# Spreading the experts' combine weights over the partitions: one-hot matmuls into PSUM in place of a DRAM round trip

### Which function is being tuned?

```python
h2 = rmsnorm(X, norm2_w).reshape(B * S, d)
logits = h2 @ router_w
probs = jax.nn.softmax(logits, axis=-1)
topw, topi = jax.lax.top_k(probs, TOP_K)          # TOP_K = 2 of 8 experts
topw = jax.nn.softmax(topw, axis=-1)
combine = jnp.sum(jax.nn.one_hot(topi, N_EXPERTS) * topw[..., None], axis=1)   # tokens x 8
shared = swiglu(h2, sh_gate, sh_up, sh_down)
gate = jnp.einsum('td,edf->etf', h2, e_gate)
up = jnp.einsum('td,edf->etf', h2, e_up)
eout = jnp.einsum('etf,efd->etd', jax.nn.silu(gate) * up, e_down)
spec = jnp.einsum('etd,te->td', eout, combine)
return X + (shared + spec).reshape(B, S, d)
```

### Which lines change?

The combine weights of 256 tokens are transposed to `combT`, with each expert's weights in rows g*32 + e: for g = 0 rounded to float32r, for g = 1 the remainder. A matmul with a one-hot `pick` of 64 rows, with a one in both of an expert's rows, then gives that expert's weights on all 128 partitions. `spread` does this for two experts at a time into one PSUM bank (banks 1 and 2 in turn, four times per half), and `weigh` reads PSUM. The second half of `down` goes to bank 7 like the first; from the first spread on, the other users of the three-bank ring have bank 0. The second half is weighed from its fourth unit on, where it was its sixth.

```diff
-    FIRST_WEIGHED = (3, 5)
+    FIRST_WEIGHED = (3, 3)
+    EP = 2
+    NSPREAD = E // EP
...
+        def weighed_of(spread):
+            return spread // NSPREAD * NM + NF + (spread % NSPREAD + 1) * EP * NF if spread >= 0 else 0
...
                 steps += tail_at(1, u)
+                while spread < 2 * NSPREAD and ("combine_out", spread // NSPREAD, 0) in before + steps and \
+                        weighed >= weighed_of(spread - 2):
+                    steps.append(("spread", spread // NSPREAD, spread % NSPREAD))
+                    spread += 1
...
-                if u - LAG == NM + 1:
+                if u - LAG == NM - 1:
                     steps.append(("down_out", 0, 0))
...
+            if u[0] == "spread":
+                return s_wtd, (u[1] * NSPREAD + u[2] + 1) * EP * NF
...
-            for h in range(2):
-                sp.wait_ge(s_cmT, h + 1)
-                sp.dma_start(comb_dram[h], combT[:, :]).then_inc(s_cst, 16)
-                sp.wait_ge(s_cst, 16 * (h + 1))
-                if h:
-                    sp.wait_ge(s_pv, 2 * NW)
-                spread = comb_dram[h].rearrange("(t e) n -> e t n", e=E)
-                per = E // 4
-                for e in range(E):
-                    sp.dma_start(cb[h][:, e], spread[e].partition_broadcast(P)).then_inc(s_cld[h][e // per], 16)
...
+            pool.memset(comb[:, :, :], 0.0).then_inc(s_pick, 1)
+            first, second = (ident[0:64, g * 32:g * 32 + E].unsqueeze(2).broadcast_to([64, E, P]) for g in range(2))
+            pool.tensor_tensor(pick[:, :, :], first, second, ALU.add).then_inc(s_pick, 1)
...
-                link(dve.tensor_copy(combT[:, :], ring_bank(u)[0:TPH * E, 0:P]))
+                link(dve.tensor_copy(combT[:, :], ring_bank(u)[0:64, 0:HT]))
+                link(dve.tensor_tensor(combT[32:64, :], ring_bank(u)[32:64, 0:HT], combT[32:64, :], ALU.subtract))
...
-                dve.tensor_tensor(hid[:, u % NH, :], hid[:, u % NH, :], cb[h][:, e].rearrange("p t n -> p (t n)"), ALU.mult).then_inc(s_wtd, 1)
+                dve.tensor_tensor(hid[:, u % NH, :], hid[:, u % NH, :], ring_bank(spread)[:, half_of(e % EP)], ALU.mult).then_inc(s_wtd, 1)
...
-                dst = take(second_down) if u == NM else ring_bank(second_down) if u > NM else bank(7)
+                if u == NM:
+                    pe.wait_ge(s_dT, 1)
                 pe.wait_ge(s_alo, u + 1)
...
+            def spread(h, i):
+                dst = take(("spread", h, i))
+                if i == 0:
+                    pe.wait_ge(s_cmT, h + 1)
+                for g in range(EP):
+                    last = pe.matmul(dst[:, half_of(g)], pick[:, EP * i + g, :], combT[:, :], start=True, stop=True, skip_group_check=True)
+                last.then_inc(s_ring, 1)
...
-                    pe.transpose(take(u)[0:TPH * E, 0:P], comb[:, :, :].rearrange("p t e -> p (t e)"), ident[:, :]).then_inc(s_ring, 1)
+                    dst = take(u)
+                    for t in range(TPH):
+                        last = pe.transpose(dst[0:64, t * P:(t + 1) * P], comb[:, t, :], ident[:, :])
+                    last.then_inc(s_ring, 1)
```

More of the change, by code:

```diff
@@ L67, in adaln_block @@
     NGU = 4
-    FIRST_WEIGHED = (3, 5)
+    FIRST_WEIGHED = (3, 3)
+    EP = 2
+    NSPREAD = E // EP
     WPARTS = 2
     rows_dram = nc.dram_tensor("score_rows", [2, NP - PLACED, 2, DH, len(QPART), T], BF16, kind="Internal").ap()
-    comb_dram = nc.dram_tensor("combine_rows", [2, TPH * E, P], F32, kind="Internal").ap()
     top = ExitStack()
@@ L279, in adaln_block @@
         ex = fb("ex", [P, NX, 2, 2 * HT])
-        cb_first = fb("cb_first", [P, E, TPH, P])
         after = ex[:, :, :, :].rearrange("p b k t -> p (b k t)")
-        SL = max(NGU * HT, 2 * 2 * HT)
         sl = after[:, 0:NGU * HT].rearrange("p (b t) -> p b t", t=HT)
-        cb = (cb_first, after[:, SL:SL + E * HT].rearrange("p (e t n) -> p e t n", e=E, n=P))
         hid = ks[:, :, :, :].rearrange("p g j t -> p (g j t)").bitcast(F32).rearrange("p (b t) -> p b t", t=HT)
@@ L295, in adaln_block @@
         r1 = fb("r1", [P, 8, TPH])
-        comb = fb("comb", [P, TPH, E])
-        combT = fb("combT", [TPH * E, P])
+        comb = fb("comb", [P, TPH, 64])
+        combT = fb("combT", [64, HT], F32R)
+        pick = fb("pick", [64, E, P], F32R)
         h2_hi = fb("h2_hi", [P, T], F32R)
@@ L347, in adaln_block @@
         s_cmT = sem("combT_out")
-        s_cst = sem("combine_stored")
-        s_cld = [[sem(f"combine_spread{h}_{i}") for i in range(4)] for h in range(2)]
+        s_pick = sem("expert_rows_picked")
         s_gu = sem("gate_and_up_products")
@@ L422, in attention_window, with expert_steps @@
             return steps
-        def expert_steps():
+        def weighed_of(spread):
+            return spread // NSPREAD * NM + NF + (spread % NSPREAD + 1) * EP * NF if spread >= 0 else 0
+        def expert_steps(before):
             last = NW - 1
@@ L430, in expert_steps @@
             steps += [("gate_up", 0, 0), ("values", last, 1), ("weighted", len(groups) - 1, 0), ("silu", 0, 0), ("gate_up", 1, 0), ("silu", 1, 0)]
-            weighed = hidden = 0
+            weighed = hidden = spread = 0
             for u in range(2 * NM + LAG):
@@ L460, in adaln_block @@
         order += left
-        order += expert_steps()
+        order += expert_steps(order)
         readers = {"place_q": (s_rel_act, "place_q"), "place_k": (s_rel_act, "place_k"), "maxima": (s_rel_act, "maxima"),
@@ L468, in adaln_block @@
                    "combine_rows": (s_rel_dve, "combine_out"), "block_out": (s_rel_dve, "block_out")}
-        second_down = ("down", NM, 0)
-        ring = [u for u in order if u[0] in readers or u == second_down]
+        ring = [u for u in order if u[0] in readers or u[0] == "spread"]
         place_of = {u: i for i, u in enumerate(ring)}
+        bank_of, last_in, before_in = {}, {}, {}
+        for u in ring:
+            spreading = any(s[0] == "spread" for s in bank_of)
+            if u[0] == "spread":
+                b = 1 + u[2] % 2
+            else:
+                b = 0 if spreading else place_of[u] % 3
+            bank_of[u], before_in[u], last_in[b] = b, last_in.get(b), u
         def released(u):
+            if u[0] == "spread":
+                return s_wtd, (u[1] * NSPREAD + u[2] + 1) * EP * NF
+            if u[0] == "block_out":
+                return s_fin, (u[1] + 1) * TPH
             reader, kind = readers[u[0]]
@@ L480, in ring_bank @@
         def ring_bank(u):
-            return bank(place_of[u] % 3)
+            return bank(bank_of[u])
         def tiles(h):
@@ L549, in _ @@
             sp.wait_ge(s_st, 16 * NT)
-            sp.wait_ge(s_cst, 32)
         @block.gpsimd
@@ L928, in _ @@
                     act.wait_ge(s_dn, (a + 1) * NM)
-                    src = ring_bank(second_down) if a else bank(7)
-                    act.activation(dT[:, half_of(a)], src[:, 0:HT], ACT.Copy, scale=gb_col[:, 0:1]).then_inc(s_dT, 1)
+                    act.activation(dT[:, half_of(a)], bank(7)[:, 0:HT], ACT.Copy, scale=gb_col[:, 0:1]).then_inc(s_dT, 1)
         @block.vector
@@ L1233, in combine @@
                 link(dve.tensor_tensor(rt[:, 4], rt[:, 4], wide(7), ALU.mult))
-                link(dve.tensor_tensor(comb[:, :, :], rt[:, 2], rt[:, 4], ALU.add))
+                dve.wait_ge(s_pick, 2)
+                twice = (rt[:, i].unsqueeze(2).broadcast_to([P, TPH, 2, E]) for i in (2, 4))
+                link(dve.tensor_tensor(comb[:, :, :].rearrange("p t (g c) -> p t g c", g=2)[:, :, :, 0:E], *twice, ALU.add))
                 dve.sem_inc(s_cm, 1)
@@ L1240, in combine_out @@
                 if h:
-                    dve.wait_ge(s_cst, 16)
-                link(dve.tensor_copy(combT[:, :], ring_bank(u)[0:TPH * E, 0:P]))
+                    dve.wait_ge(s_ring, place_of[("spread", 0, NSPREAD - 1)] + 1)
+                link(dve.tensor_copy(combT[:, :], ring_bank(u)[0:64, 0:HT]))
+                link(dve.tensor_tensor(combT[32:64, :], ring_bank(u)[32:64, 0:HT], combT[32:64, :], ALU.subtract))
                 dve.sem_inc(s_rel_dve, 1)
@@ L1256, in weigh @@
                 h, e = u // NM, u % NM // NF - 1
-                if u % NF == 0 and e % (E // 4) == 0:
-                    dve.wait_ge(s_cld[h][e // (E // 4)], 16 * (E // 4))
+                spread = ("spread", h, e // EP)
+                if u % NF == 0 and e % EP == 0:
+                    dve.wait_ge(s_ring, place_of[spread] + 1)
                 dve.wait_ge(s_prod, u + 1)
-                dve.tensor_tensor(hid[:, u % NH, :], hid[:, u % NH, :], cb[h][:, e].rearrange("p t n -> p (t n)"), ALU.mult).then_inc(s_wtd, 1)
+                dve.tensor_tensor(hid[:, u % NH, :], hid[:, u % NH, :], ring_bank(spread)[:, half_of(e % EP)], ALU.mult).then_inc(s_wtd, 1)
             def block_out(h):
@@ L1485, in take @@
             def take(u):
-                i = place_of[u]
-                if i >= 3:
-                    pe.wait_ge(*released(ring[i - 3]))
```

(18 more changed lines are left out.)

### What did one profiled run look like?

How to read it: one execution, slowest core, us unless ns; L and a number is a source line. 1 busy time by engine, 2 the same in 40 slices (tenths; PEclk the granted TensorE clock), 3 DMA queues, 4 the chain that set the end, 5 groups by cost and what they waited for, 6 DMA issues and landing times.

```text
span 272.8 us, 3728 instructions; the slowest of 8 cores (264.4 to 272.8 us)
## 1 busy us (share of the span) xinstructions
PE 218.4 (80%) x1251; PEld 143.5 (53%) x1251; DVE 199.0 (73%) x378; ACT 109.4 (40%) x216; POOL 166.9 (61%) x229
## 2 busy tenths in 40 slices
PE   6883598364999996969876499999999947969994
PEld 5532133121457886768332234445444737869892
DVE  3567999999999998601568378877898356883991
ACT  1245000000102000061554278778868744753761
POOL 2151999797699999900301366766768435353893
PEclk9796679857699996885699689999999986979998
DMA  6100000000000000001138322211112150005201
GB/s 141 35 0 0 5 0 0 0 0 0 0 0 0 2 0 0 0 0 52 67 115 180 52 60 58 53 38 42 51 55 59 34 125 0 0 4 91 66 0 38
DMA packets 10162, 9.71 MB, mean 36 GB/s; under 512 B 1312, under 2 KB 8544, under 8 KB 10144
## 3 DMA queue, kind: packets, MB, share of 16 engines
q1 hardware_dynamic: 9856, 9.09, 13.6%
q10 hardware_dynamic: 288, 0.39, 0.6%
HBM read 8.02 MB, written 1.46 MB: 35 GB/s over the span
## 4 chain that ended last, share of the span: by engine, by line
DVE 42%; PE 29%; DMA 12%; POOL 6%; issue 5%; ACT 4%; SPq 1%; DVEq 0%; POOLq 0%; ACTq 0%
DVE tb L1047 8%; DVE sprod L1061 6%; POOL act_lo L703 5%; PE psum L1516 4%; DVE sh L1063 4%; PE psum L1541 3%; PE psum L1555 3%; DVE negm L1151 3%; DMA ks<-score_rows 3%; PE psum L1411 3%; PE psum L1307 2%; DMA ex<-combine_rows 2%; DVE tmp L1037 2%; DMA cb_first<-combine_rows 2%; DMA wmod_sb<-wmod 2%
## 5 line engine op out<-in xcount | busy, mean ns | idle before, releaser
L1151 DVE TENSOR_REDUCE negm<-psum 128x1 f32<-128x512 f32 x64 | 42.3, 689 | 13.7 <-PE psum L1516 12.4
L703 POOL TENSOR_TENSOR act_lo<-ks,act_hi 128x256 fp32r<-128x256 f32 x36 | 28.3, 807 | 20.5 <-ACT act_hi L896 20.5
L847 ACT ACTIVATE ex<-psum 128x1024 f32<-128x1024 f32 x32 | 32.4, 1021 | 10.9 <-PE psum L1541 10.6
L1516 PE MATMUL psum<-ks,qs 128*128 128x512 bf16 x64 | 24.9, 396 | 4.9 <-DMA ks<-score_rows 4.3
L1376 PE MATMUL psum<-tb,ident 128*128 128x512 f32 x22 | 15.4, 844 | 10.7 <-DVE tb L1047 6.7
L1584 PE MATMUL psum<-h_hi,w_hi 128*128 128x256 f32 x72 | 22.1, 307 | 2.2 <-DVE ks L1253 2.2
L1411 PE MATMUL psum<-amp,ident 128*128 128x128 f32 x96 | 22.9, 412 | 0.0
L659 POOL TENSOR_TENSOR amp<-py,sh 128x1024 f32<-128x1024 f32 x6 | 22.8, 3831 | 0.1
L1253 DVE TENSOR_TENSOR ks<-psum,ex 128x256 f32<-128x256 f32 x36 | 15.0, 418 | 9.2 <-ACT ex L885 8.9
L896 ACT ACTIVATE act_hi<-ks 128x256 fp32r<-128x256 f32 x36 | 14.9, 415 | 16.6 <-DVE ks L1260 15.8
L1555 PE MATMUL psum<-ex,v_ext 128*32 128x256 f32 x256 | 20.9, 399 | 0.8 <-ACT ex L847 0.7
(11 more groups left out here) (266 smaller groups left out, 521.1 us busy)
## 6 DMA issues: line engine op xcount, KB each, us to landing
w_raw<-w_experts SPq DMA_DIRECT2D x9, 384.0 KB, 3.4
cb_first<-combine_rows SPq DMA_DIRECT2D x8, 128.0 KB, 5.9
ex<-combine_rows SPq DMA_DIRECT2D x8, 128.0 KB, 6.3
score_rows<-parts SPq DMA_DIRECT2D x2, 288.0 KB, 3.0
qs<-score_rows SPq DMA_DIRECT2D x2, 288.0 KB, 5.1
ks<-score_rows SPq DMA_DIRECT2D x2, 288.0 KB, 7.3
wmod_sb<-wmod ACTq DMA_DIRECT2D x1, 384.0 KB, 6.2
score_rows<-parts SPq DMA_DIRECT2D x2, 192.0 KB, 2.4
```

The lines of the kernel that those rows point to most:

```text
L703: pool.tensor_tensor(act_lo[:, u % NA, :], hid[:, u % NH, :], act_hi[:, u % NA, :], ALU.subtract).then_inc(s_alo, 1)
L847: act.activation(ex[:, n % NX], psum[:, 3 + 2 * (n % 2):5 + 2 * (n % 2), :], ACT.Exp, scale=SCALE).then_inc(s_ex, 1)
L1151: dve.tensor_reduce(negm[:, w % 2, i // 2, i % 2:i % 2 + 1], ring_bank(u), AX, ALU.max, negate=True).then_inc(s_rel_dve, 1)
L1516: pe.matmul(dst, qs[:, p, tt * P:(tt + 1) * P], ks[:, g, p, :], start=True, stop=True).then_inc(s_ring, 1)
```

### What were the times without the change?

| | before |
|---|---|
| time, median of 3 runs | 273.61 us |
| span of the profiled execution, slowest core (core 2) | 272.8 us |
| spans of the 8 cores | 264.4 to 272.8 us |
| mean granted TensorE clock, dies 0 and 1 | 0.882, 0.893 |
| busy: PE, DVE, ACT, POOL | 218.4, 199.0, 109.4, 166.9 us |
| share of the chain that ended last: DVE, PE, DMA | 42%, 29%, 12% |
| DMA packets; under 512 bytes | 10162; 1312 |

### Faster or slower?

The edit cost 1.5% of the run time.

| | before | after |
|---|---|---|
| time, median of 4 runs each | 272.87 us | 277.04 us |
| ratio, 95% interval | | 1.015 (1.0109 to 1.0192) |
| span of the profiled execution, slowest core | 272.8 us (core 2) | 275.0 us (core 7) |
| spans of the 8 cores | 264.4 to 272.8 us | 272.4 to 275.0 us |
| busy: PE, DVE, ACT, POOL | 218.4, 199.0, 109.4, 166.9 us | 221.0, 196.2, 111.3, 166.3 us |

Medians are of all runs and ratios of the runs in the faster of the chip's two states, so a ratio need not be the quotient of two medians; two of the ten runs with the filled stand (third experiment) were in the slower state, and the median of the other eight is 274.63 us.

A forecast was written before the change was run, and what follows sets the result against it. It took two transfers of combine weights to stand on the chain that ends last, in the expert feed-forward. 3.0 + 2.1 + 1.0 - 1.5 = 4.6 us off 273.6 gave 269.0 us, range 265.5 to 272.0.

The forecast's parts named there:

- The first half's router comes 3.0 us earlier: First half: VectorE's 3.56 us wait for loads becomes 0.6 us, so the second half's router comes about 3.0 us earlier.
- The second half holds 3.1 us: Second half, weights' transfers replaced: 2.1 us gained from products at TensorE's pace and some 1.0 us from less backlog.
- 2.1 us of products slower than TensorE's pace: Second half's last 12 product steps: 15.0 us before, 12.8 at TensorE's pace, a gain of 2.1 us.
- 1.0 us of backlog: Second half's end: VectorE's weighing and GpSimd's low parts no longer run on behind the last product, some 1.0 us gained.
- The price is 1.5 us: Second half's added matmuls (2.2 us at most, partly in TensorE's stream) and TensorE's wait for copied weights: 1.5 us charged.
- the new path: Transpose, two VectorE operations and matmuls replacing store and loads: second half's 8.4 us until weights arrive become about 1.5.
- The strongest way to slower: Spreads wait for banks still being weighed: six stands like 2.12 us lose 12.7 against 6.1 won; about 280 us.

The follow-up runs named there:

- third experiment: Changed kernel with TensorE's wait for the second half's copied weights filled by six float32 matmuls on constant data; 274.97 us, ratio 1.0099 to the kernel before.

### Why the prediction failed

The time was forecast as 269.0 us, 1.7% faster than the 273.6 us measured until then. It was 277.04 us beside 272.87 us, 1.5% slower. **The main cause is TensorE standing 2.96 us, in its own queue, for the second half's copied weights, with a lower clock behind the stand; with that wait alone taken away the kernel took 272.43 us.** That is the loss; the forecast gain is missing besides because the second half's added matmuls, with the short stands and gaps around them, cost 4.0 us more. Point by point:

- *The first half's router comes 3.0 us earlier, because VectorE no longer waits 3.56 us for the loads.* Right in kind for the cores that set the time, and 3.9 us in size: from the first transposes of combine weights to the second, core 2 went from 29.3 to 25.4 us (a part of it is the clock, granted 0.85 before and 1.00 after in the 25 us ahead of the second transposes). On core 0, whose loads landed in 3.2 us instead of 5.9, the gain was only 0.4. I had read one core and not seen that the loads differ so much between cores.
- *The second half holds 3.1 us: 2.1 us of products slower than TensorE's pace and 1.0 us of backlog.* The sum came out on core 2, but not for the transfers' sake alone. With the second half's spreads (the matmuls that spread the weights) left out, the stretch from the second transposes to the end took 28.4 us, against 31.7 us on core 2 before: 3.3 us, 2.6 of them up to VectorE's last product and 0.7 behind it. But before, core 2 had twelve matmuls at 0.21 us in that stretch, where 0.12 is the full-clock pace: some 1.1 us by my estimate. On cores 0, 1 and 5, which kept the full clock and had loads of 3.4 to 3.7 us, the stretch was 28.8 or 28.9 us before, so the room was 0.5 us at most.
- *The price is 1.5 us, for the second half's added matmuls and TensorE's wait together.* **This step failed.** In the changed kernel that stretch is 36.7 us, so the price was 8.3 us. It falls apart as follows. Filling the stand with other matmuls brought it to 34.25 us where the filling ran at the full clock, so 2.4 us are the clock. Taking the wait away (by reading the first half's weights) brought it to 32.4, so 1.9 us more are the stand (2.96 us, of which 1.09 come back as a stand at the next spread). Leaving the spreads out brought it to 28.4, so 4.0 us are the four spreads, 1.7 us by their own time (four times 0.43) and the rest the short stands and the gaps around them.
- *Why I sized it wrong.* I took the new path to be as long as its operations, about 1.5 us. But the copy is one step in VectorE's ordered list, behind some 2.2 us of the first half's weighings and products. The trace of the kernel before showed this: the transposes were at 241.08, and the copy came at 243.34 in VectorE's timeline:

```profile
243.34 0.27 DVE L1243 COPY combT<-psum 16x128 f32<-16x128 f32 x1
```

Then only a transfer waited for that copy. Now TensorE does, and as its queue keeps its order, all later products stand behind the wait. The Trainium skill, "TensorE: Matmul & The Clock Gate", section "Step-by-step: what each phase is for", says that "The MATMULs themselves stay in program order"; the trace agrees, with no product between 238.75 and 241.71 though the gate and up products of the next unit needed nothing from the copy: with the spread moved behind two units, they ran in just that time.
- *The clock.* Behind the stand 19 or 20 matmuls of products and two spreads ran at the lower pace, and from 236 to 250 us every core was granted 0.76. With the wait taken away every core was granted 1.00 there; with the spread moved two units back, seven cores 0.88 and one 1.00. The prediction had no term for it. Nor is it new with the change: all eight cores of the kernel before stood 2.1 us at the same transposes, and behind that five of them fell (to 0.78 to 0.90 over 14 us) and three kept 1.00; why those three did isn't shown. The same page of the Trainium skill, section "What's actually happening", puts it as "the default state is throttled, and activity releases the throttle"; the trace agrees as far as it goes: with the stand filled, the products behind it ran at 1.00 on all eight cores.
- *The strongest way to slower was named as six spreads, each standing about 2.1 us for a bank that VectorE still reads, and 280 us.* The side was right and the mechanism was not. Such stands were 0.70 and 0.48 us in the first half of the changed kernel and 0.18 us in the second (core 0), 1.4 us in all. Of the price of 8.3 us, 4.3 came from one spread, the first of the second half, and it waited for its input and not for its bank.

What the change could give is also measured. With the spread moved behind two units, the whole computation took 274.02 us, ratio to before 1.0053 (1.0015 to 1.0091): most of the loss is undone, nothing is won. Without the second half's spreads it took 268.27 us, 4.9 us less than the kernel before beside it (273.2 us). So that much was there to be won, from the transfers and from the lower clock that most cores had before, whose shares weren't measured apart; the second half's spreads alone spend 4.2 us of it (272.43 against 268.27 us), on the engine that bounds the second half. Whether the earlier weighing of the second half or the bank shared by its two `down` sums takes a further part wasn't tried alone; a wait of 0.21 us at that bank is seen in the changed kernel.

### What carries over to other kernels?

A transfer that is waited for costs only the engines that wait; put in its place an operation of the bounding engine, and the price is that operation's whole time plus every stand that its inputs cause in that engine's ordered queue. So read, in the trace before, when the input will really be ready (with what stands ahead of it in the producer's queue), and place the consumer that much later among other work. When a trace has cores that do the same work, compare their stretches between two marks first: here the stretch with the first half's loads became 3.9 us shorter without them on a core where they landed late, and 0.4 us on one where they didn't. And compare the granted clock of each stretch before a difference is put down to the transfers: in the second half two cores with the same loads of 3.4 us differed by 2.1 us, one granted 1.00 and the other 0.76.

### What did the runs show of the hardware?

- The same eight broadcast loads landed in 3.2 us (median, core 0) or 5.9 us (core 2) in one execution, and the spans before differed by 8.4 us between cores. In the changed kernel, without them, they differed by 2.6 us.
- In the kernel with the spread moved, cores with the same instructions and the same stands (0.81 and 0.61 us) were granted 1.00 (one core) or 0.88 (seven) from 236 to 250 us, which made the stretch from the second transposes of the combine weights to the end 32.4 or 33.9 us.
- In the kernel before, a stand of 2.1 us at the second transposes was followed by no matmul at the lower pace on three cores and by 12 to 27 on the other five, in one execution.
- In the second half VectorE's weighing took 0.65 us on average when it read two tiles in SBUF (before, core 2), and 0.41 us with one of them in PSUM (after, core 7); GpSimd's low parts beside it went from 0.86 to 0.73 us (250 to 270 us). In the first half, where GpSimd was busy half of the time and not nine tenths, the weighing of two SBUF tiles mostly took 0.42 us. What this gave in time wasn't tested by itself.
